# Weighted adjacency build: moving one-hots by visit, from an iota in SBUF

**Profile.** One profiled execution on the slowest core, in us unless ns is written; L12 is line 12 of the kernel. 1 busy time (PEld: TensorE's weight loads), 2 busy tenths in 40 slices (PEclk: granted clock), 3 DMA queues, 4 the chain that ended last, 5 costly groups with the idle time before them and its releaser, 6 DMA issues. The chain is left out here.

```text
span 6287.1 us, 94157 instructions
## 1 busy us (share of the span) xinstructions
PE 4156.0 (66%) x26748; PEld 2887.6 (46%) x26749; DVE 3563.4 (57%) x4995; ACT 1539.8 (24%) x2987; POOL 2655.2 (42%) x2304
## 2 busy tenths in 40 slices
PE   4666544569846666665665666656666553799999
PEld 2334433469823333333333333333333332699888
DVE  3305879888755655655565555655555555995000
ACT  2343344611300011112222222323333333111000
POOL 3320266079654444444444444444444423684000
PEclk9687666689967877777887777878777765899999
DMA  5455662456432233333333333334343442567887
GB/s 154 136 162 129 171 230 112 169 185 231 165 86 72 68 89 87 89 101 95 112 110 105 110 107 118 120 110 124 114 132 118 126 148 86 184 234 256 292 301 266
DMA packets 594218, 912.44 MB, mean 145 GB/s; under 512 B 107140, under 2 KB 519187, under 8 KB 574862
## 3 DMA queue, kind: packets, MB, share of 16 engines
q1 hardware_dynamic: 412752, 521.23, 25.1%
q10 hardware_dynamic: 117359, 250.68, 11.0%
q0 software_dynamic: 63984, 139.16, 9.2%
HBM read 608.73 MB, written 311.95 MB: 146 GB/s over the span
## 5 line engine op out<-in xcount | busy, mean ns | idle before, releaser
L1806 POOL DMA_INDIRECT at_qg<-q_d,at_slot x1616 | 1568.2, 970 | 1864.4 <-DVE at_S L2191 1335.2
L1016 PE MATMUL bw_ps<-bw_mov,bw_sta 128*128 128x392 bf16 x7056 | 1781.5, 372 | 588.5 <-issue 508.8
L1016 PEld LDWEIGHTS bw_ps<-bw_mov,bw_sta 128*128 128x128 bf16 x7056 | 667.9, 106 | 1120.5 <-issue 911.5
L2110 PE MATMUL at_psk<-at_kp,at_hot 128*128 x4848 | 672.1, 242 | 706.4 <-issue 429.9
L2110 PEld LDWEIGHTS at_psk<-at_kp,at_hot 128*128 128x128 bf16 x4848 | 459.1, 105 | 1094.2 <-issue 919.9
L2185 DVE TENSOR_TENSOR at_qg<-at_qg,at_psk 128x816 f32<-128x816 f32 (+1 forms) x303 | 273.9, 904 | 1151.4 <-remote 928.8
L1038 ACT COPY xall<-bw_ps 128x392 f32<-128x392 f32 x520 | 252.3, 485 | 1608.3 <-remote 817.0
L843 DVE TENSOR_TENSOR bw_mov<-bw_ps,lo 128x3136 bf16<-128x3136 f16 x294 | 524.1, 1782 | 197.4 <-PE bw_ps L1016 107.9
L918 PE MATMUL ba_ps<-ba_mov,ba_sta 128*128 128x196 bf16 x2368 | 383.0, 331 | 341.6 <-issue 151.5
L999 DVE TENSOR_TENSOR bw_sta<-bw_raw,kw 128x1024 bf16<-128x1024 bf16 x882 | 555.5, 683 | 0.0
L1596 PE MATMUL at_p3t<-tile,room 128*128 128x256 f32 (+1 forms) x2450 | 524.8, 376 | 4.6 <-ACT room L1179 4.6
(11 more groups left out here) (555 smaller groups left out, 5254.6 us busy)
## 6 DMA issues: line engine op xcount, KB each, us to landing
tile<-adw_d SPq DMA_DIRECT2D x23, 6272.0 KB, 18.7
adw_d<-xall ACTq DMA_DIRECT2D x65, 1568.0 KB
adj_d<-ba_stage ACTq DMA_DIRECT2D x50, 1568.0 KB
l0raw<-adj_d SPq DMA_DIRECT2D x50, 1568.0 KB, 6.6
tile<-adj_d SPq DMA_DIRECT2D x50, 1568.0 KB, 6.5
adw_d<-bw_stage ACTq DMA_DIRECT2D x33, 1568.0 KB
at_rel<-rel_d SPq DMA_DIRECT2D x101, 512.0 KB
et_attr<-in_edge_attr SPq DMA_DIRECT2D x48, 1024.0 KB
```

What stands on the lines that cost most here:

```text
L1016: ins = pe.matmul(self.ps[:, bass.DynSlice(place, WCOL)], self.sta[:, k, u // 2, :, u % 2], self.mov[:, u // 2, :, u % 2], start=False, st ...
L1806: pool.indirect_dma_start(out=self.rows[:, ring, b, :], out_offset=None, in_=self.q_d[:, :], in_offset=bass.IndirectOffsetOnAxis(ap=self.s ...
L2110: ins = pe.matmul(ps_k[:, at:at + KW], hot[:, par, sum(ROUNDS[:r]) + u, :], kp[:].rearrange("p j k n -> p (j k n)")[:, bass.DynSlice(place ...
```

**Timings so far.**

- median time: 6278.12 us
- profiled execution, its time: 6289.86 us
- its span: 6287.1 us
- PE / PEld busy: 4156.0 us (66%) / 2887.6 us (46%)
- DVE busy: 3563.4 us (57%), 4995 instructions
- POOL busy: 2655.2 us (42%), 2304 instructions
- ACT busy: 1539.8 us (24%)
- `mov` made (L843, 128x3136): 524.1 us, 294 times, 1782 ns each
- first and last `mov`: at 1767.6 and 5081.0 us
- stretch 2600 to 5000 us: PE, DVE, POOL busy: 1484.56, 1355.08, 1087.62 us of 2400
- granted TensorE clock in that stretch: 0.78

**Reference program.**

```python
h = relu(layernorm(x))                       # ahead of each layer
# attention: per edge, q[src] . k[dst] per head, then a softmax over the edges of a dst
scores = jnp.einsum('ehd,ehd->eh', q[src], k[tgt]) / np.sqrt(HEAD_DIM)
...
# last layer
gathered = edge_val[:, None] * x[edge_col]
agg = jax.ops.segment_sum(gathered, edge_row, num_segments=N_NODES)
return agg @ W + b
```

**Patch.** The moving one-hots are no longer made with one VectorE instruction for 8 visits, from the doubled iota in PSUM and a broadcast of the keys. There is a new tile `bw_keys`, into which the 8 keys of a block are converted to FP32; then 8 `tensor_scalar` instructions of 128x392 follow, each of them comparing the FP16 iota in SBUF with a number per partition. `mov` is laid out by visit, so that TensorE reads 392 adjacent numbers instead of every second. The moving one-hots come after the stationary ones now, and the semaphore that tells TensorE of the block is raised by the last comparison. The raw one-hots of the stationary side still come from the iota in PSUM.

```diff
--- before.py
+++ after.py
@@ -955,7 +955,8 @@
 
     def __init__(self, nc, c, ctx, ring):
         self.nc, self.c, self.ring = nc, c, ring
-        self.mov = ctx.enter_context(nc.sbuf_tensor("bw_mov", [P, ring // 2, WCOL, 2], BF16))
+        self.mov = ctx.enter_context(nc.sbuf_tensor("bw_mov", [P, ring, WCOL], BF16))
+        self.keys, self.s_keys = ctx.enter_context(nc.sbuf_tensor("bw_keys", [P, UV], F32)), c.sem("bw_keys")
         self.sta = ctx.enter_context(nc.sbuf_tensor("bw_sta", [P, 3, ring // 2, P, 2], BF16))
         self.raw = ctx.enter_context(nc.sbuf_tensor("bw_raw", [P, UV // 2, P, 2], BF16))
         self.s_raw = c.sem("bw_raw")
@@ -992,11 +993,14 @@
         v = slice(u0 // 2, (u0 + UV) // 2)
         ve.wait_ge(self.s_hot, t + 1)
         pairs_of_one_hots(ve, self.raw[:, :, :, :], self.iota, c.kw[:, 0, bass.DynSlice(t, UV)], P).then_inc(self.s_raw, UV)
+        ve.tensor_copy(self.keys[:], c.lo2[:, bass.DynSlice(t, UV)]).then_inc(self.s_keys, UV)
         ve.wait_ge(self.s_vis, t + UV)
-        pairs_of_one_hots(ve, self.mov[:, v, :, :], self.iota, c.lo2[:, bass.DynSlice(t, UV)], WCOL)
         ve.wait_ge(self.s_raw, t + UV)
         for k in range(3):
-            ins = ve.tensor_tensor(self.sta[:, k, v, :, :], self.raw[:, :, :, :], pairs(c.kw[:, 1 + k, bass.DynSlice(t, UV)]).unsqueeze(2).to_broadcast([P, UV // 2, P, 2]), ALU.mult)
+            ve.tensor_tensor(self.sta[:, k, v, :, :], self.raw[:, :, :, :], pairs(c.kw[:, 1 + k, bass.DynSlice(t, UV)]).unsqueeze(2).to_broadcast([P, UV // 2, P, 2]), ALU.mult)
+        ve.wait_ge(self.s_keys, t + UV)
+        for u in range(UV):
+            ins = ve.tensor_scalar(self.mov[:, u0 + u, :], c.iota, self.keys[:, u:u + 1], None, ALU.is_equal)
         ins.then_inc(self.s_hot, UV)
 
     def registers(self, t):
@@ -1013,7 +1017,7 @@
             pe.wait_ge(self.s_hot, t + 2)
         place = (regs[u % UV] % WBANKS) * 512
         for k in range(3):
-            ins = pe.matmul(self.ps[:, bass.DynSlice(place, WCOL)], self.sta[:, k, u // 2, :, u % 2], self.mov[:, u // 2, :, u % 2], start=False, stop=True, skip_group_check=True)
+            ins = pe.matmul(self.ps[:, bass.DynSlice(place, WCOL)], self.sta[:, k, u // 2, :, u % 2], self.mov[:, u, :], start=False, stop=True, skip_group_check=True)
         if u % 2 == 1:
             ins.then_inc(self.s_vis, 2)
```

**After the run.** Slower: a run takes 2.0% more time than it did.

The changed kernel takes 6404.54 us (median of 8 runs, 6391.88 to 6422.71) beside 6282.28 us for the kernel before (8 runs): a ratio of 1.020, 95% interval 1.018 to 1.022. In a later comparison, beside some of the experiments, it took 6346.51 us against 6199.42 us, 1.024 (1.0225 to 1.026). The profiled execution has a span of 6390.7 us, 103.6 us more than before; between the first and the last moving one-hot lie 3429 us instead of 3313 us, 1.2 us more for each of 98 groups, so that all of it is in the attention loop.

The account below looks back on a forecast made before the run. The attention loop was taken as bound by a cycle of GpSimd's gathers and VectorE's reduction, with one block per group on the path: 98 times -0.3 to +0.2 us, -30 to +20 us, likeliest nothing: 6275 us, range 6200 to 6400 us.

Parts of the forecast that it names:

- What a block costs: VectorE's block of one-hots: eight comparisons 1.4 to 1.9 us plus keys 0.1 us replace 1.78 us, so -0.3 to +0.2 us.
- two of three blocks end in idle time: Attention loop: of a group's three one-hot blocks, two run beside the gathers and end in VectorE's idle time; one counts.
- The cycle of 34 us: Attention loop, per group: gathers 20.4 us, GpSimd waiting 13.8 us, a few microseconds until VectorE resumes, then some 10 us of VectorE.
- The strongest way to the other side: Attention loop: 2350 more VectorE instructions delay VectorE or slow gathers, 1 to 2 us a group, about 6420 us; slower 0.32.

**Why the prediction was wrong.**

The forecast was 6275 us, no measurable change, with slower by over 0.5% at 0.32. The kernel became 2.0% slower, 6404.54 us, above the range.

**Main cause.** The change moved the moving one-hots behind the stationary ones, which are products of the raw one-hots. With that order alone, all else as before, the kernel lost 111 us of the change's 147 us in the same comparison (1.018 and 1.024); with the whole change, its key conversion first and the old order, it lost nothing measurable (1.001). In the new order the products come right behind the raw one-hots and wait for them, which the 1.70 us of the moving instruction had hidden: a block with the order alone takes 4.40 us instead of 4.10 us, with 0.21 us of it this wait. On the one block of a group that lies between VectorE's long wait and the reduction these 0.30 us would make 29 us in 98 groups. The remaining 80 us or so show as longer waits of VectorE for TensorE, whose matmuls crawl beside GpSimd's indirect gathers: 13.98 us with the order alone in a group where the whole change with the old order has 9.41 us. How the order lengthens these waits is argued, not shown. The prediction did not speak of the order at all: that the diff also moved a whole instruction within the block was left out.

**What a block costs** was forecast as -0.3 to +0.2 us, by 0.17 to 0.24 us for a comparison. A comparison takes 0.232 us from start to start, inside that. The eight cost 1.85 us instead of 1.70 us (the forecast took the duration of the old instruction, 1.78 us, where the next one starts after 1.70 us), and the conversion 0.1 us. The term that was missed is the wait of nearly 0.2 us for the raw one-hots: 4.1 became 4.57 us, 0.46 us more where at most 0.2 was allowed. By the forecast's own sum this is 98 times 0.46, 45 us, so the missed term explains only a part of the 122 us. The Trainium skill, page "VectorE: DVE Perf Modes", section "The TRN2 errata — SBUF-src ops pay a fixed extra latency per instruction", says that a source in SBUF costs a fixed time per instruction and that small operands suffer most. The trace agrees in kind: 2048 columns take 0.65 us from start to start, 0.32 ns a column, and 392 take 0.232 us, 0.59 ns a column. But 84 columns took 0.09 us, and the three do not lie on one line, so how much of each of the eight is fixed is not shown; a part that is the same for all three is at most 0.09 us.

**That two of three blocks end in idle time** was the step that failed. VectorE's 13 us of idle time were read as slack, into which work beside the gathers may grow for nothing. They are a wait for TensorE, and its end moves with what VectorE does ahead of it. Idle work of 0.27 us in each of the two blocks beside the gathers, and nothing else, changed the time by 108 us, where this step allows almost nothing; and the sign was the other one, as the kernel became faster (0.983), with groups that mostly fell into pairs of some 20 and 44 us instead of twice 33.6 us. With the change, the wait ahead of the products of all blocks more than doubled, from 149.5 to 344.2 us in 2400 us. So the loss is not a price per microsecond of VectorE. With the order exchanged and nothing else, the time went into one group of four, the first after each turn of TensorE's loop: 24 of these take 820 us, against 735 us in the whole change with the old order, and the other 72 take 2450 and 2455 us.

**The cycle of 34 us** (gathers, some microseconds, 10 us of VectorE) was right as a description, and its price for the one block that it counted is not contradicted: 0.27 us more in that block in each of 98 groups makes 26 us, and the time rose by 20 us (9 to 27). What the sum had wrong is that the gathers and the microseconds after them stay as they are when the other blocks change.

**The strongest way to the other side** named about the right result, 6420 us by 1 to 2 us in each group (1.2 us measured), but for other reasons, so the agreement is luck. The page "SBUF — State Buffer" of the Trainium skill, section "SBUF: two separate sides", states that VectorE in a mode that takes the port pair shared with GpSimd keeps GpSimd from writing the descriptors of its transfers. By that rule the eight comparisons in SBUF could have slowed the gathers; here it is not the cause, for a gather took 964 ns before and 959 ns after, and the comparisons with the old order cost nothing measurable.

**What stays open.** Why TensorE crawls is not shown, only that it goes with the indirect gathers: with half of them as plain transfers the long crawl was gone and the kernel took 0.80 of the time, a part of which is that GpSimd issued a group's transfers in 14.7 instead of 18.9 us. That the order brings the loss is measured both ways; how it does is argued. Length does not decide alone. Blocks of 4.33 us (the change with the old order) cost 10 us against the kernel before, which is within the noise; blocks of 4.37 us made of idle work in the old order gained 91 us; blocks of 4.40 us in the new order lost 111 us. The lengths differ by hundredths of a microsecond and the times by 200 us. So it may be that the loop falls into one rhythm or another at small shifts of any kind, and not by the order as such. No run excludes this, as no second variant with the new order and another length of block was timed but the change itself. Nor was idle work as long as the change's 0.46 us. The last quarter of the loss, 36 us, goes with the 0.17 us by which the whole change's block is longer than that of the order alone, and lies in the other three of four groups (2498 us for 72 of them, against 2450 us); it was not tested by itself. In the traces of the first measurement both kinds of group are longer with the change, the 24 by 38 us and the 72 by 73 us. The kernel before was not traced in the later comparisons.

**What to carry to other kernels.**

Before a diff is costed by its instructions, list what it reorders: an instruction between a producer and its reader hides the producer's latency, and moving it away puts that latency on the path even if its own time is unchanged. Idle time of an engine that ends with another engine's event is not slack until that other engine is shown not to need what comes ahead of it. In this loop, where one engine slows several times over in a stretch of every group, the response to small shifts was neither linear nor of one sign; a variant that only adds idle work, in one place at a time, showed that in one comparison. Read from its trace how long the idle work really is before it is set beside the change: here it was 0.27 us where 0.46 us had been worked out.

**What the runs showed of the hardware.**

- TensorE beside indirect gathers of GpSimd: after some 8.7 us of gathers one matmul or weight load per 0.70 us or a multiple of it, until about 4 us after the last issue, at a granted clock of 1.00 at the start of the stretch as well as at 0.50 later. The recorded starts run ahead of what others see: in the kernel with the order alone, one closing matmul has its start at 2272.39 us, and its semaphore rose at 2286.61 us. With half of the gathers as plain transfers of GpSimd's own queue, of the same bytes, the kernel took 20% less; the issues of a group then also took 14.7 us instead of 18.9 us.
- Two regimes of one loop: even groups of 33.6 us, or pairs of about 20 and 44 us, from the same instructions plus 0.27 us of idle work in two blocks of each group.
- VectorE, comparisons of an FP16 source in SBUF, from start to start: 84 columns 0.09 us, 392 columns 0.232 us, 2048 columns 0.65 us. An instruction that reads what the one right before it wrote, guarded by a semaphore, started some 0.21 us after that one's end.
- The kernel before took 6282.28 us beside the first measurement of the change and 6190.0 and 6199.42 us in the two later comparisons, on two chips, and its own runs lay within 34, 41 and 19 us in these three.
